# Selective-scan and mixture-of-experts layer on 8 cores: a softplus step moved from VectorE to GpSimd, and another order of work in the tail

## What was changed

It moves the correction term `d` of the windows behind the warm-up to GpSimd, and the last two steps of the early units' top-2 mask with it (`p6`, `q6` in place of VectorE's `q6`). In the tail it sums group 14 inside the last window and group 15 ahead of the early projection of tiles 2, projects tiles 0 and 1 to the end ahead of the early projection of tile 3, and runs the parts of the late units in a written order of their own, with all down matmuls of unit 2 ahead of those of unit 3. Unit 3's first normalisation and the second half of both units' last one go to VectorE, unit 3 begins its sums with the shared expert, the bias `b2` is added inside the shared expert's bank by TensorE, and the exp-and-log tables are loaded once, behind the last Silu. The bias of the projection is added in the backward windows instead of the forward ones. Some slots of the front tables are moved by one to five places (left out here, but for those of window 3 and the full windows).

```diff
-POOL_3 = table((-12, "hs0"), (-6, "hl2"), (-6, "hs1"), (-4, "hl3"), (-2, "hs2"), (-2, "hs3"), (1, "hl0"), (8, "hl1"))
-DVE_3 = table((31, "d0"), (35, "d1"), (36, "dx0"), (39, "d2"), (40, "dx1"), (43, "d3"), (43, "dx2"), (48, "dx3"))
+DVE_3 = table((36, "dx0"), (40, "dx1"), (43, "dx2"), (46, "dx3"))
+POOL_3 = table((-12, "hs0"), (-6, "hl2"), (-6, "hs1"), (-4, "hl3"), (-2, "hs2"), (-2, "hs3"), (1, "hl0"), (8, "hl1"),
+               (27, "d0"), (31, "d1"), (35, "d2"), (39, "d3"))
...
-DVE_FULL = table((31, "d0"), (35, "d1"), (36, "dx0"), (39, "d2"), (40, "dx1"), (43, "d3"), (43, "dx2"), (46, "dx3"))
-POOL_FULL = table((2, "hs0"), (2, "hl2"), (6, "hs1"), (6, "hl3"), (10, "hs2"), (14, "hs3"), (18, "hl0"), (22, "hl1"))
+DVE_FULL = table((36, "dx0"), (40, "dx1"), (43, "dx2"), (46, "dx3"))
+POOL_FULL = table((2, "hs0"), (2, "hl2"), (6, "hs1"), (6, "hl3"), (10, "hs2"), (14, "hs3"), (18, "hl0"), (22, "hl1"),
+                  (27, "d0"), (31, "d1"), (35, "d2"), (39, "d3"))
...
-PROJ_EARLY = {60: (0,), 61: (1,), 62: (2, 3,)}
+PROJ_EARLY = {61: (0,), 62: (1,)}
...
      table((26, "t1"), (26, "t2"), (26, "t3"), (26, "t4"), (26, "t6"), (26, "t5"), (30, "x3"), (30, "w3"), (30, "y3"),
-           (30, "z3"), (30, "k3"))))
-
-TAIL_PE = (("tr",), ("lg",), ("up0",), ("up1",), ("up2",), ("up3",), ("up4",), ("ct",),
-           *[(f"dn{e}",) for e in range(EALL + 1)])
-TAIL_ACT = (("g1", "r1"), ("n0", "n1"), ("xt",), ("ab", "ex", "ln"), ("g3", "r3"), ("h0", "h1"), ("h2", "h3"), ("h4", "h5"), ("h6", "h7"), ("h8",),
-            ("ct",), ("g2", "r2"), ("n2", "n3"))
-TAIL_DVE = (("b0", "b1", "v0", "v1", "e1"), ("x1", "y1", "z1", "k1"), ("lg", "lc", "q1", "q2", "q3", "q4", "q5"), ("t1", "t2", "t3", "t4", "t5"), ("x3", "y3", "z3", "k3", "q6"),
-            *[(f"a{e}",) for e in range(EALL)], ("s2", "b2", "b3", "v2", "v3", "e2"), ("x2", "y2", "z2", "k2"))
+           (30, "z3"), (30, "k3"), (30, "p6"), (30, "q6"))))
+
+TAIL_PE = ("", "2tr 3tr", "2lg 3lg", "2up0 3up0 2up1 3up1", "2up2 2up3 2up4 3up2 2ct 3up3 3up4",
+           "2dn0 2dn1 3ct 2dn2 2dn3 2dn4 2dn5 2dn6 2dn7 2dn8", "3dn0 3dn1 3dn2 3dn3 3dn4 3dn5 3dn6 3dn7 3dn8")
+TAIL_ACT = ("2g1 2r1 3g1 3r1", "2n0 2n1", "2xt 3xt", "2ab 2ex 2ln 3ab 3ex 3ln", "2g3 2r3 3g3 3r3",
+            "2h0 2h1 3h0 3h1", "2h2 2h3 3h2 3h3", "2h4 2h5 2h6 2h7 2h8 3h4 3h5 2ct 3h6 3h7 3h8 3ct", "2g2 2r2 2n2",
+            "3g2 3r2 3n2")
+TAIL_DVE = ("2b0 2b1 2v0 2v1 2e1 3b0 3b1", "2x1 3v0 2y1 3v1 2z1 3e1 2k1", "3x1 3y1 3z1 3k1 3n0 3n1",
+            "2lg 2lc 2q1 2q2 2t1 2q3 2t2 2q4 2t3 2q5 2t4 2t5 3lg 3lc 3q1 3q2 3t1 3q3 3t2 3q4 3t3 3q5 3t4 3t5",
+            "2x3 2y3 2z3 2k3 2q6 3x3 3y3 3z3 3k3 3q6",
+            "2a0 2a1 2a2 2a3 2a4 2a5 2a6 2a7 2a8", "2b2 2b3 2v2 2v3 2e2 3a0 2x2 2y2 2z2 2k2 2n3",
+            "3a1 3a2 3a3 3a4 3a5 3a6 3a7 3a8 3b2 3b3 3v2 3v3 3e2 3x2 3y2 3z2 3k2 3n3")
+
+
+def unit_and_name(names):
+    return [(int(each[0]), each[1:]) for each in names.split()]
+
+
+def of_unit(phases, k):
+    own = [name for names in phases for at, name in unit_and_name(names) if at == k]
+    return {name: n + 1 for n, name in enumerate(own)}
...
@@ -466,6 +480,10 @@
 
         def tail_bank(t):
             return last_proj[t // 2][:, t % 2 * DM:(t % 2 + 1) * DM]
+
+        def expert_at(x, n):
+
+            return (NEXP + n) % EALL if x is late[-1] else n
 
         def proj_bank(w, t):
 
@@ -683,7 +701,11 @@
 
 
             for x in units:
-                sp.wait_ge(x.m_act, x.act["n3"])
+                if x.tail:
+                    sp.wait_ge(x.m_act, x.act["n2"])
+                    sp.wait_ge(x.m_dve, x.dve["n3"])
+                else:
+                    sp.wait_ge(x.m_act, x.act["n3"])
                 sp.dma_start(a["out"][x.k * UNIT:(x.k + 1) * UNIT, :].rearrange("(t p) m -> p t m", t=2),
                              x.x1).then_inc(s_out, 16)
             sp.wait_ge(s_out, 16 * len(units))
@@ -929,9 +951,10 @@
                 for x, parts in zip(early, EARLY_PARTS):
                     for name in parts[1].get(STEPS + phase, ()):
                         expert(x, name)
-                for x in late:
-                    for name in names:
-                        expert(x, name)
+                for k, name in unit_and_name(names):
+                    expert(units[k], name)
+                if "3ct" in names:
+                    nc.scalar.preload_act_table_set(EXP_AND_LOG)
 
         @block.gpsimd
         def _(pool):
@@ -946,6 +969,12 @@
                         pool.wait_ge(s_pe, FRONT.pe_at(f, f"c{by}"))
                     pool.wait_ge(s_pool, FRONT.pool_at(f, f"hs{by}"))
                     op = nc.gpsimd.tensor_copy(xi[:, k % 2, 0:TAPS - 1], halo[:, of.dir, k, :])
+                elif kind == "d":
+
+                    pool.wait_ge(s_act, FRONT.act_at(f, f"E{k}"))
+                    if k:
+                        pool.wait_ge(s_pe, FRONT.pe_at(f, f"sm{k - 1}"))
+                    op = nc.gpsimd.tensor_scalar(soft_d(f, k), soft_e(f, k), 1.0, -1.0, ALU.add, ALU.add)
                 else:
 
                     pool.wait_ge(s_act, FRONT.act_at(f, f"X{k}"))
@@ -1033,9 +1062,19 @@
                 elif name == "z3":
                     pool.wait_ge(x.m_pool, x.pool["y3"])
                     op = nc.gpsimd.tensor_tensor(x.root, sq, x.root, ALU.mult)
-                else:
+                elif name == "k3":
                     pool.wait_ge(x.m_pool, x.pool["z3"])
                     op = nc.gpsimd.tensor_tensor(x.root, x.soft, x.root, ALU.mult)
+                elif name == "p6":
+
+                    pool.wait_ge(x.m_dve, x.dve["q5"])
+                    op = nc.gpsimd.tensor_scalar(x.rank, x.rank, 1.5, None, ALU.is_lt)
+                else:
+
+                    pool.wait_ge(x.m_pool, x.pool["p6"])
+                    pool.wait_ge(s_set_pool, 1 + len(early))
+                    op = nc.gpsimd.tensor_tensor(x.comb[:, :, 0:NEXP], x.rank,
+                                                 x.root.rearrange("p (t e) -> p t e", t=2), ALU.mult)
                 op.then_inc(x.m_pool, 1)
 
             def window(w):
@@ -1176,7 +1215,7 @@
                     elif t < 2:
                         dve.wait_ge(s_staged, x.staged(t))
                     else:
-                        dve.wait_ge(x.m_dve, x.dve["s2"])
+                        dve.wait_ge(x.m_dve, x.dve[f"a{EALL - 1}" if x.tail else "s2"])
                     src = x.s_a if t < 2 else x.x1
                     op = nc.vector.bn_stats(x.stats[:, t // 2, t % 2, :], src[:, t % 2, :])
                 elif kind == "v":
@@ -1186,7 +1225,11 @@
                 elif kind == "e":
                     n = int(k) - 1
                     dve.wait_ge(x.m_dve, x.dve[f"v{2 * n + 1}"])
-                    op = nc.vector.tensor_scalar(x.veps[:, n, :], x.mv[:, n, :, 1], EPS, None, ALU.add)
+                    if x.tail:
+                        op = nc.vector.tensor_scalar(x.veps[:, n, :], x.mv[:, n, :, 1], EPS, None, ALU.add)
+                    else:
+                        for t in range(2):
+                            op = nc.vector.tensor_scalar(x.veps[:, n, t:t + 1], x.mv[:, n, t, 1:2], EPS, None, ALU.add)
                 elif kind in "xyz":
 
                     v, y = x.roots[int(k) - 1]
@@ -1211,6 +1254,13 @@
                     else:
                         dve.wait_ge(x.m_dve, x.dve[f"y{k}"])
                         op = nc.vector.scalar_tensor_tensor(y, sq, 1.5, y, ALU.add, ALU.mult)
+                elif kind == "n":
+
+                    t = int(k)
+                    dve.wait_ge(x.m_dve, x.dve[f"k{t // 2 + 1}"])
+                    src = x.s_a if t < 2 else x.x1
+                    op = nc.vector.tensor_scalar(x.x1[:, t % 2, :], src[:, t % 2, :], x.rstd[:, t // 2, t % 2:t % 2 + 1],
+                                                 x.shift[:, t // 2, t % 2:t % 2 + 1], ALU.mult, ALU.add)
                 elif name == "k3":
 
                     dve.wait_ge(x.m_dve, x.dve["z3"])
@@ -1279,11 +1329,8 @@
                         op = nc.vector.tensor_reduce(x.rank, x.cmp_gt, AX.X, ALU.add)
                     else:
 
-                        if x.tail:
-                            dve.wait_ge(x.m_dve, x.dve["k3"])
-                        else:
-                            dve.wait_ge(x.m_pool, x.pool["k3"])
-                        dve.wait_ge(s_set_pool, 1 + len(units if x.tail else early))
+                        dve.wait_ge(x.m_dve, x.dve["k3"])
+                        dve.wait_ge(s_set_pool, 1 + len(units))
                         op = nc.vector.scalar_tensor_tensor(x.comb[:, :, 0:NEXP], x.rank, 1.5,
                                                             x.root.rearrange("p (t e) -> p t e", t=2),
                                                             ALU.is_lt, ALU.mult)
@@ -1296,19 +1343,22 @@
                     op = nc.vector.tensor_tensor(v, v, x.mb[:, :], ALU.mult)
                 elif kind == "a":
 
-                    e = int(k)
```

(109 more changed lines are left out.)

15 lines of the change are left out of this document (8 added, 7 removed), and 16 rows, old and new, of tables (ACT_2, ACT_FULL, EARLY_PARTS).

## The computation

```python
def selective_scan(xc, dt, Bm, Cm, A, Dp):          # 512 channels x 16 states
    def step(h, ins):
        x_t, dt_t, B_t, C_t = ins
        h = jnp.exp(dt_t[..., None] * A) * h + (dt_t * x_t)[..., None] * B_t[:, None, :]
        return (h, jnp.einsum('bdn,bn->bd', h, C_t))
    ...
    return ys.swapaxes(0, 1) + xc * Dp

def mamba_block(x, in_W, conv_w, conv_b, xproj_W, dt_W, dt_b, A_log, Dp, out_W):
    xi, z = jnp.split(x @ in_W.T, 2, axis=-1)
    xc = silu(causal_conv(xi, conv_w) + conv_b)       # 4 taps, per channel
    x_dbl = xc @ xproj_W.T                            # 16 + 16 + 16 columns
    dt = jax.nn.softplus(x_dbl[..., :16] @ dt_W.T + dt_b)
    y = selective_scan(xc, dt, Bm, Cm, -jnp.exp(A_log), Dp)
    return (y * silu(z)) @ out_W.T

y = concatenate([mamba(x, fwd), flip(mamba(flip(x), bwd))])
x1 = layernorm(x + y @ proj_W.T + proj_b)
logits = x1 @ routing_W.T + expert_bias               # 8 experts, the best 2 of each token
combine = top2(sqrt(softplus(logits)))
routed = sum_e combine[e] * (silu(x1 @ rW1[e] + rb1[e]) @ rW2[e] + rb2[e])
shared = silu(x1 @ sW1 + sb1) @ sW2 + sb2
out = layernorm(x1 + shared + routed)
```

## Where the time went without the edit

| | us |
|---|---|
| time, median of 3 runs | 732.45 (731.72 to 734.8) |
| profiled execution, its own time | 737.65 |
| its span on the slowest core (core 4) | 735.8 |
| spans of the 8 cores | 726.1 to 735.8 |
| VectorE busy | 617.6 (84%) |
| TensorE busy | 576.8 (78%) |
| GpSimd busy | 530.4 (72%) |
| ScalarE busy | 477.6 (65%) |

### One profiled run, no edit

How to read it: one execution, slowest core, us unless ns; L and a number is a source line. 1 busy time by engine, 2 the same in 40 slices (tenths; PEclk the granted TensorE clock), 3 DMA queues, 4 the chain that set the end, 5 groups by cost and what they waited for, 6 DMA issues and landing times.

```text
span 735.8 us, 6661 instructions; the slowest of 8 cores (726.1 to 735.8 us)
## 1 busy us (share of the span) xinstructions
PE 576.8 (78%) x1774; PEld 256.2 (35%) x1774; DVE 617.6 (84%) x885; ACT 477.6 (65%) x846; POOL 530.4 (72%) x256
## 2 busy tenths in 40 slices
PE   8896889789755686797786798787459577899994
PEld 3342334234211131242221252222025353466783
DVE  2496897589898999998999996998998987795646
ACT  3667877889776677777776667655854468431633
POOL 0056777758699889999889997866999879881000
PEclk9998899999977699899699887677658598599897
DMA  4187553058903636464734350515553030000000
GB/s 136 50 270 227 175 173 115 17 188 273 241 0 105 199 107 223 104 215 133 200 111 133 82 190 0 175 57 158 100 140 118 0 116 0 1 0 15 3 13 29
DMA packets 28171, 84.46 MB, mean 115 GB/s; under 512 B 3851, under 2 KB 5397, under 8 KB 22758
## 3 DMA queue, kind: packets, MB, share of 16 engines
q1 hardware_dynamic: 28134, 84.04, 38.3%
HBM read 57.41 MB, written 9.83 MB: 91 GB/s over the span
## 4 chain that ended last, share of the span: by engine, by line
PE 49%; ACT 16%; DVE 15%; issue 10%; POOL 6%; DMA 3%; SPq 1%; DVEq 0%; ACTq 0%; POOLq 0%
DVE h L1366 8%; PE mb L1472 7%; PE mb L1503 6%; PE fb L1514 5%; ACT da L893 5%; PE fb L1503 5%; PE y L1649 4%; DVE u L1340 3%; POOL u L973 3%; POOL p L987 3%; PE mb L1540 2%; DMA dtx_s<-dtx_d 2%; PE y L1472 1%; PE fb L1589 1%; PE fb L1627 1%
## 5 line engine op out<-in xcount | busy, mean ns | idle before, releaser
L1366 DVE TENSOR_TENSOR_SCAN h<-da,state,u 128x512 f32<-128x512 f32 x256 | 311.8, 1263 | 12.3 <-ACT da L893 11.3
L987 POOL TENSOR_TENSOR p<-h,c_rows 128x2048 f32<-128x2048 f32 (+1 forms) x78 | 288.0, 3698 | 45.8 <-DVE h L1366 36.0
L893 ACT ACTIVATE da<-dt_s,a_neg 128x512 f32<-128x512 f32 x384 | 256.2, 686 | 78.4 <-DVE h L1366 70.8
L973 POOL TENSOR_TENSOR u<-dtx_s,b_rows 128x512 f32<-128x512 f32 (+2 forms) x95 | 231.9, 2443 | 36.1 <-DVE h L1354 31.7
L1649 PE MATMUL y<-p,fold 128*32 128x512 f32 x504 | 80.3, 717 | 33.6 <-POOL p L987 33.6
L1354 DVE SCALAR_TENSOR_TENSOR h<-da,u 128x512 f32<-128x512 f32 x128 | 82.6, 683 | 16.1 <-ACT da L893 13.7
L1340 DVE TENSOR_TENSOR u<-b_ps,dtx_s 128x1024 f32<-128x1024 f32 x64 | 89.5, 1399 | 4.3 <-ACT b_ps L802 2.2
L1514 PE MATMUL fb<-x_t,fw 128*128 128x512 f32 x128 | 64.2, 626 | 7.4 <-ACT xi L773 3.3
L1503 PE MATMUL mb<-xi,fw 128*128 128x512 f32 x112 | 51.0, 598 | 6.9 <-ACT xc L775 4.9
L1472 PE MATMUL mb<-zs,ident 128*128 128x512 f32 x48 | 32.8, 772 | 22.2 <-DVE dt_and_rows L1159 11.2
L1503 PE MATMUL fb<-xi,fw 128*128 128x512 f32 x64 | 34.3, 686 | 9.4 <-ACT xi L773 9.4
(11 more groups left out here) (310 smaller groups left out, 855.8 us busy)
## 6 DMA issues: line engine op xcount, KB each, us to landing
dt_s<-dt_d SPq DMA_DIRECT2D x16, 1024.0 KB, 8.2
dtx_s<-dtx_d SPq DMA_DIRECT2D x16, 1024.0 KB, 10.4
dt_s<-p SPq DMA_DIRECT2D x32, 256.5 KB, 3.1
dtx_s<-dt_and_rows SPq DMA_DIRECT2D x32, 256.0 KB, 2.7
b_rows<-bc SPq DMA_DIRECT2D x5, 1024.0 KB, 6.6
dt_d<-dt_and_rows SPq DMA_DIRECT2D x16, 256.0 KB, 2.5
dtx_d<-dt_and_rows SPq DMA_DIRECT2D x16, 256.0 KB, 2.1
c_rows<-bc SPq DMA_DIRECT2D x16, 256.0 KB, 6.2
```

The source lines that it names most:

```text
L893: nc.scalar.activation(da[s % DA][:, :], src, ACT.Exp, scale=a_neg[:, w.dir, s:s + 1]).then_inc(s_exp, 1)
L973: nc.gpsimd.tensor_tensor(u[:, at + own:at + 4, :], dtx_s[:, i % 2, own:4, :], b_rows[:, w.buf, q:q + 1, :].broadcast_to([P, 4 - own, T]), ...
L987: op = nc.gpsimd.tensor_tensor(p[:, to:to + count, :], h[:, at:at + count, :], c_rows[:, q:q + 1, :].broadcast_to([P, count, T]), ALU.mult)
L1366: nc.vector.tensor_tensor_scan(h[:, s % RING, :], da_s, u_s, state[:, w.dir, s:s + 1], ALU.mult, ALU.add).then_inc(s_scan, 1)
```

## Measured

The kernel now needs 0.99% more time.

The changed kernel took 741.05 us in the median of 4 runs (736.96 to 797.15), and the kernel before 732.09 us (729.79 to 734.8). The ratio is 1.0099, with a 95% interval of 1.0054 to 1.0144: the change made the kernel about 1% slower. One of the four runs, that of 797.15 us, was disturbed by a much lower TensorE clock on one die and is left out of the ratio.

The account below looks back on a forecast made before the run. The prediction took the kernel's end as one chain after the last scan. The tail's 2.2 + 1 + 4 = 7.2 us plus 3 us in the full windows made 10.2 us, so 732.45 becomes 722.3 us, between 715 and 730.

Parts of the forecast that it names:

- Moving the steps to GpSimd gives 3 us: Full windows: 12 subtractions costing VectorE 15.4 us go to GpSimd at about 1 us each; 3 us gained.
- the strongest other way: Full windows: GpSimd's 12 extra microseconds delay the products and hold up the scans in full, 737 us; slower had chance 0.06.
- The first part of the tail gives 2.2 us: After the last scan: the last group's sum can come 6.6 us earlier, of which 2.2 us was counted.
- Order and comb transposes give 1 us: Tail: ordering the units, hiding the comb transposes and dropping one add per unit makes about 1 us.
- The end gives 4 us net: Kernel end: no table loads, four normalisations become one on each of two engines, less unit 2's statistics in VectorE's adds; 4 us.
- the 7.2 forecast: Whole tail: its three parts, 2.2 + 1 + 4, were to save 7.2 us.
- The rival of a lowered TensorE clock: Follow-up rival, no chance given: the denser tail lowers TensorE's clock, costing its gain; 735 us or more with the steps back.

## Review

### Why the prediction was wrong

The forecast was 722.3 us, faster; the kernel took 741.05 us, 1% slower than before. The stages named here are the full windows, stretches of 64 scans of some 110 us each, then the last window with the early expert units in it, and the tail. They are compared on cores whose TensorE clock had no stretch at 0.81 of full speed.

**The main cause.** The change moved twelve 128x512 steps of the softplus, (1 + e) - 1, from VectorE to GpSimd. With only those put back on VectorE the kernel took 725.12 us, 1.2% faster than before instead of 1% slower; with only those moved, and nothing else changed, it took 744.54 us, 1.6% slower. In the second full window GpSimd was busy 101.9 of 110.0 us before, and 109.0 of 114.4 us with only the steps moved; in the whole change, where about 3 us more come from the bias (below), 109.1 of 116.8 us. VectorE was relieved of 2.4 us only. GpSimd makes the products that use up the scans' results and that TensorE sums, and its share of the chain of waits that ended last went from 6% to 15%.

**Moving the steps to GpSimd gives 3 us. Failed.** This is the step that failed, in size and in sign. With only the steps moved the first three full windows grew from 329.3 to 339.8 us, a cost of 10.5 us (324.9 to 329.3 us on six cores before, 337.5 to 340.1 us on eight after). Three things were wrong with the step. The price was taken as 1 us, below a two-tile product of the same width, and was 1.92 us. The saving of 15.4 us was read off one core, where two of the twelve took 4.79 and 4.11 us and ended within 0.3 us of the end of a GpSimd product; on the six cores without a stretch at 0.81 in these windows the twelve cost VectorE 6.8 to 9.0 us. And GpSimd's idle time, 33.6 us over the windows, was taken as room, though 23.9 us of it are waiting for the scan of the group at hand. An added GpSimd instruction that nothing reads, 2.10 us long, twelve times, lengthened the three windows by 6.6 us on one core, so time on GpSimd costs even when nobody waits for the result. How the 10.5 us divide between that and TensorE's waiting for the steps is open: the added instruction also slowed VectorE's own steps by 3.7 us in two windows, and TensorE's waits for the steps, 10.3 us before, were 8.1 us with only them moved. The case named as the strongest other way, GpSimd's extra work delaying the products, at 737 us, came nearest to the outcome; a chance of 0.06 for slower was far too low for it.

**The first part of the tail gives 2.2 us. Near in size, its mechanism not shown.** From the last scan to the first up matmul took 18.7 us before on the core that the prediction read and 20.8 us on another, and 17.0 us after: 1.8 to 3.8 us. The prediction had the earlier last sum do this; but with the bias of the projection put back, and the new order kept, the first up matmul came 20.7 us after the last scan again.

**Order and comb transposes give 1 us. About right.** From the first up to the first down matmul it was 18.8 to 19.3 and then 18.3 us.

**The end gives 4 us net. Too high.** From the last down matmul to the end 10.5 us became 8.0 us, but the down matmuls took 19.2 instead of 17.6 us: 0.9 us net. The statistics of unit 2, which the prediction charged here, did not hold TensorE up: it runs through the down matmuls without a wait. But the 9-row matmuls of the bias `b2` now stand among the 128-row ones, and there the pairs follow each other at 0.63 us instead of 0.43, eight times; unit 3's comb transposes, 0.22 us, stand among them too. The tail as a whole gave 3.1 us against the core that the prediction read and 5.7 us against another, of the 7.2 forecast.

**What the sum left out: the bias.** The bias of the projection was moved into two backward windows, as four products of 0.62 us in each, and TensorE is on the path there. With the steps on VectorE, putting the bias back as well brought the two windows from 112.1 and 112.6 to 109.0 and 109.2 us, and the last window and tail grew by 6.4 us. The move only shifts 6.5 us from the end to the middle; 3.0 us of what the tail seems to win are this, nearly all of the 3.1 us or about half of the 5.7 us.

**What the sum left out: the last window.** It fell from 136.2 to 125.8 us. Part of this is five small steps of VectorE that had cost 8.5 us there: sums of two elements per row at 1554 ns and a product of sixteen at 1920 ns, in place of 0.2 us. Split into one-element sums, and the product moved to GpSimd, with nothing else changed, the kernel took 724.62 us, 0.9883 of the time before; the whole change without the twelve steps, these small ones included, was no faster (725.12 us, 0.9884), and without either it was 0.4% slower than before. They were the useful part of the change, and the prediction passed over it.

**The rival of a lowered TensorE clock.** It does not explain the loss: the kernel with the twelve steps put back has the same tail and is faster, and the one with only those moved has the old tail and is slower. It does set which core is slowest: in the changed kernel one core's tail took 77.5 us at a mean granted clock of 0.76, and another's 62.5 us at 0.92. With the twelve steps and the small steps undone, the new tail stood with only the bias and the moved slots, and the kernel took 735.1 us, 0.4% slower than before, although one core's tail was 62.5 us; on another core TensorE ran at a granted clock of 0.51 within the down matmuls and the tail took 67.4 us.

### What to carry to other kernels

GpSimd was busy for 93% of a window and had no room to take work, even though it showed tens of microseconds of idle time: ask what the idle time waits for, and price the moved instruction on the new engine by a row of the same operation, or by a bound from above. List the smallest instructions of a busy engine by mean time: a sum on two elements that takes 1.5 us is a stall, and splitting or moving five such steps was worth 1.2% here. Read a saving off several cores, and see whether a mean comes from a few long ones. A stage that gets shorter because work was moved out of it has to be summed with the stage that the work went to, and compared with the spread that unchanged work shows: the old tail took 65.0 to 68.2 us from core to core.

### What the hardware showed that was not expected

- A one-source step of 128x512 with two additions takes 1924 ns on GpSimd, and the product of two tiles of that width 1275 ns. On VectorE the same step took 0.39 to 1.43 us in the full windows, and 4.11 and 4.79 us where it ended with a GpSimd product.
- Pairs of matmuls 256 wide followed each other on TensorE at 0.43 us while all had 128 rows, and at 0.63 us where pairs of 9 and of 128 rows alternated, at a granted clock of 1.0 in both.
- A VectorE sum on 128x2 float32 took 3.47 us beside GpSimd products of 2.4 us and ended within 0.02 us of the end of one; the same sum as two of 128x1 took 0.21 us in all, and 128x2 sums in the tail, where GpSimd stands still, 0.17 us. By that the trace agrees with the Trainium skill, page SBUF — State Buffer, section Who interferes with whom, which says that VectorE and GpSimd share a pair of ports as an exclusive lock for a whole instruction, taken by VectorE in its two-port modes; that the width of one element leaves this mode is only what the two durations suggest.
- Besides 0.5 and 1.0 the trace has a third level of the granted clock. Core 5 of the changed kernel had it while TensorE was busy without a gap:

```profile
700.00:725.00 25.00, 25.00 (x94) 19.21 (x93) 8.50 (x21) 8.03 (x18) 0.00 (x0) 0.81 0.03 11
```

The Trainium skill, page TensorE: Matmul & The Clock Gate, Part 1, tells of a current limit that takes a whole die to 13/16 of the clock. The level fits (0.81), but only cores 4 and 5 of their die ran at it here, and cores 6 and 7 had a mean clock of 0.88 and 0.87 and ended 17 us earlier.
